# The first convolution of a graph network: its second dense group of a turn gathers its source rows; its counts are still built and stored

### What does this kernel compute?

```python
def conv(h, W, b):
    m = jnp.concatenate([h[dst], h[src], edge_attr], axis=1) @ W + b
    return jax.ops.segment_sum(m, dst, num_segments=n_nodes)
h = jax.nn.relu(conv(x, W1, b1))
h = jax.nn.relu(conv(h, W2, b2))
return conv(h, W3, b3)
```

### What was edited?

In the first pass only position 0 is now multiplied. Position 2 is still counted and its counts are stored as before, but its rows are gathered like those of positions 1 and 3, so a turn has three gathers of 11 indirect DMAs and one multiplication, which runs while position 2 is counted. Nothing is multiplied while position 0 is counted, and no multiplication is left over after the last turn. `data` grows to three slots; the scratch tile `rare_data` becomes an alias of the last one, and the gather into that slot also waits for the products of position 0 of its own turn. Passes 2 and 3 have the same work as before.

```diff
-    LAG = 1 if first else 0
+    gathered = list(range(1, TURN)) if first else POS_P
+    multiplied = [0] if first else list(range(NQ))
+    added_at = {q: (POS_P[-1] if first else POS_E[q] + 1) for q in multiplied}
+    NR, NZ = len(gathered), len(multiplied)
...
-        data = sb("data", [P, len(POS_P), GC, WIDE], BF16)
+        data = sb("data", [P, NR, GC, WIDE], BF16)
-        rare_data = sb("rare_data", [P, GC, WIDE], BF16)
+        rare_data = data[:, NR - 1] if first else sb("rare_data", [P, GC, WIDE], BF16)
...
             with pool.Fori(0, KT) as k:
-                for p, pos in enumerate(POS_P):
+                for p, pos in enumerate(gathered):
                     pool.wait_ge(s_idx[p], k + 1)
                     pool.wait_ge(s_part, k * H + (nth[pos] + 1))
                     gate(pool)
+                    if first and p == NR - 1:
+                        pool.wait_ge(s_part, k * H + (H + 1))
+                        gate(pool)
                     for j in range(GC):
                         pool.indirect_dma_start(
...
-            def dense(k, q, count=True, between={}):
+            def dense(k, q, between):
+                multiply = not first or q - 1 in multiplied
...
-                    for hi in range(i * BLOCKS // GC, (i + 1) * BLOCKS // GC):
+                    for hi in range(i * BLOCKS // GC, (i + 1) * BLOCKS // GC if multiply else 0):
...
-                        mm = pe.matmul(p_z[:, 0:PARTS], adj[:, (q + LAG) % 2, hi, :], hs[:, hi, :],
+                        mm = pe.matmul(p_z[:, 0:PARTS], adj[:, (q - 1 if first else q) % 2, hi, :], hs[:, hi, :],
                                        start=(hi == 0), stop=(hi == BLOCKS - 1))
...
                         if first:
-                            by_window(k, pos, None)
+                            by_window(k, pos, gathered.index(pos) if pos in gathered else None)
...
-            if first:
-                dense(KT, 0, count=False)
-                scatter(KT, 0, KT * H + 1)
...
                                 if i == 2 and pos - 1 in POS_P:
                                     finish(k, pos - 1)
+                                    sum_places(k, pos)
...
-            if first:
-                place_slots(KT, 0)
-                sum_z(KT, 0)
-                finish_dense(KT, 0, KT * H + 1, dense_begin_of(KT, 0))
```

More of the change, by code:

```diff
@@ L693, in conv_pass @@
         sb, ps, sem = chip.scope(ctx)
-        idx = sb("idx", [P, len(POS_P), GC], I32)
-        data = sb("data", [P, len(POS_P), GC, WIDE], BF16)
+        idx = sb("idx", [P, NR, GC], I32)
+        data = sb("data", [P, NR, GC, WIDE], BF16)
         rare_idx = sb("rare_idx", [P, GC], I32)
-        rare_data = sb("rare_data", [P, GC, WIDE], BF16)
+        rare_data = data[:, NR - 1] if first else sb("rare_data", [P, GC, WIDE], BF16)
         rare_hot = sb("rare_hot", [P, GC, P], BF16)
@@ L729, in conv_pass @@
         p_node = ps("p_node", [P, CH])
-        s_idx = [sem(f"s_idx{p}") for p in range(len(POS_P))]
-        s_row = [sem(f"s_row{p}") for p in range(len(POS_P))]
+        s_idx = [sem(f"s_idx{p}") for p in range(NR)]
+        s_row = [sem(f"s_row{p}") for p in range(NR)]
         s_w = sem("s_w")
@@ L803, in far_turns @@
                 for q in range(NQ)])
-        done_with = lambda pos: [q for q, p in enumerate(POS_E) if p + 1 == pos]
-        dense_before = lambda pos: sum(p + 1 < pos for p in POS_E)
+        done_with = lambda pos: [q for q in multiplied if added_at[q] == pos]
+        dense_added_by = lambda pos: sum(added_at[q] <= pos for q in multiplied)
+        copies_before = lambda pos: sum(p < pos for p in POS_E if p not in gathered)
         @block.sync
@@ L869, in _ @@
                     turn(k)
-                sp.wait_ge(s_z, KT * NQ + 1)
+                sp.wait_ge(s_z, KT * NZ + 1)
                 sp.wait_ge(s_kept[0], 16 + 16 * (NE // 2))
@@ L907, in _ @@
         def _(pe):
-            columns = lambda pos: slice(0, WIDE) if pos in POS_P else slice(PARTS, PARTS + EA)
+            columns = lambda pos: slice(0, WIDE) if pos in gathered else slice(PARTS, PARTS + EA)
             def rows_of_edges(pos, slot, j):
@@ L920, in by_feature @@
             def by_feature(n):
-                if hots[n] not in POS_P:
+                if hots[n] not in gathered:
                     return pe.matmul(p_node[0:EA, 2 * P:3 * P], by_place[:, D:], chip.ident[:, :], start=True, stop=True)
@@ L928, in further_products @@
                 for j in range(GC):
-                    if pos not in POS_P:
+                    if pos not in gathered:
                         mm = pe.matmul(to(EA), rare_data[:, j, PARTS:PARTS + EA], rare_hot[:, j, :],
@@ L939, in further_products @@
                                        start=False, stop=False)
-                return with_ea(False, True) if pos in POS_P else mm
+                return with_ea(False, True) if pos in gathered else mm
             def further(k, pos, m, x):
@@ L975, in turn @@
                 n = nth[pos]
-                if pos in POS_P:
-                    pe.wait_ge(s_by_sum, k * len(POS_P) + (POS_P.index(pos) + 2))
+                if pos in gathered:
+                    pe.wait_ge(s_by_sum, k * NR + (gathered.index(pos) + 2))
                 else:
-                    pe.wait_ge(s_by_place, k * NQ + (POS_E.index(pos) + 2))
+                    pe.wait_ge(s_by_place, k + 2)
                 pe.wait_ge(s_added, k * H + (n + 1))
-                pe.wait_ge(s_dense_added, k * NQ + (dense_before(pos + 1) + 1))
+                pe.wait_ge(s_dense_added, k * NZ + (dense_added_by(pos) + 1))
                 pe.wait_ge(s_nodes, k + 1)
@@ L991, in by_window @@
                 if first:
-                    pe.wait_ge(s_by_place, k * NQ + (sum(p < pos for p in POS_E) + 1))
-                pe.wait_ge(s_by_sum, k * len(POS_P) + (sum(p < pos for p in POS_P) + 1))
+                    pe.wait_ge(s_by_place, k + (copies_before(pos) + 1))
+                pe.wait_ge(s_by_sum, k * NR + (sum(p < pos for p in gathered) + 1))
                 gate(pe)
                 products(pos, slot).then_inc(s_part, 1)
-            def dense(k, q, count=True, between={}):
+            def dense(k, q, between):
+                multiply = not first or q - 1 in multiplied
                 for i in range(GC):
                     m = q * GC + i
-                    if count and first:
+                    if first:
                         pe.wait_ge(s_pair, k * EM + (m + 1))
@@ L1014, in dense @@
                         mm.then_inc(s_count, 1)
-                    if i == 0 and first:
+                    if i == 0 and first and multiply:
                         pe.wait_ge(s_adj, k * EM + (q * GC + 2))
@@ L1030, in dense @@
                         between[i]()
-                mm.then_inc(s_z, 1)
+                if multiply:
+                    mm.then_inc(s_z, 1)
             def scatter(k, q, added):
-                pe.wait_ge(s_zs, k * NQ + (q + 1))
-                pe.wait_ge(s_to_window, k * NQ + (q + 1))
-                pe.wait_ge(s_dense_added, k * NQ + (q + 1))
+                pe.wait_ge(s_zs, k * NZ + (q + 1))
+                pe.wait_ge(s_to_window, k * NZ + (q + 1))
+                pe.wait_ge(s_dense_added, k * NZ + (q + 1))
                 pe.wait_ge(s_nodes, k + 1)
@@ L1072, in _ @@
                     if pos in POS_P:
-                        by_window(k, pos, POS_P.index(pos))
+                        by_window(k, pos, gathered.index(pos))
                         if pos == POS_P[-1]:
@@ L1093, in _ @@
                             between[3] = lambda pos=pos: turn(k, pos)
-                        dense(k, POS_E.index(pos), between=between)
-            if first:
-                dense(KT, 0, count=False)
-                scatter(KT, 0, KT * H + 1)
+                        dense(k, POS_E.index(pos), between)
             pe.wait_ge(s_added, KT * H + 1)
-            pe.wait_ge(s_dense_added, KT * NQ + (LAG + 1))
+            pe.wait_ge(s_dense_added, KT * NZ + 1)
             gate(pe)
@@ L1169, in summed @@
                     act.wait_ge(s_added, k * H + 1)
-                    act.wait_ge(s_dense_added, k * NQ + (LAG + 1))
+                    act.wait_ge(s_dense_added, k * NZ + 1)
                 finished_quads(act, quads_of(act, chip.quads, k - 1), stage, summed)
@@ L1177, in _ @@
                 for pos in range(TURN):
-                    if pos in POS_P:
-                        p = POS_P.index(pos)
+                    if pos in gathered:
+                        p = gathered.index(pos)
                         act.wait_ge(s_row[p], k * (16 * GC) + 16 * GC)
@@ L1183, in _ @@
                           .then_inc(s_idx[p], 1)
-                        if pos == POS_P[-1]:
-                            nodes(k)
-                    elif first:
+                    if pos == POS_P[-1]:
+                        nodes(k)
+                    if first and pos in POS_E:
                         q = POS_E.index(pos)
```

(30 more changed lines are left out.)

### What did one profiled run look like?

The page is one execution under the profiler, slowest core; times in us unless marked ns, Lnnn a source line. Parts: engine busy times, 40 slices in busy tenths (PEclk is TensorE's granted clock), DMA queues, the critical chain, the costliest instruction groups (busy, mean ns, idle before and its releaser), DMA issues. The chain is left out here.

```text
span 8695.9 us, 172495 instructions
## 1 busy us (share of the span) xinstructions
PE 7038.5 (81%) x54244; PEld 5713.1 (66%) x54245; DVE 4541.2 (52%) x6264; ACT 2259.8 (26%) x3485; POOL 5748.6 (66%) x5901
## 2 busy tenths in 40 slices
PE   4888888878889789887688788888867887888885
PEld 3666666658788788787566666666656666666664
DVE  6666667642222322222456565666645565666665
ACT  3555555520000000000222222222232222222223
POOL 3555555537777677775477777777737777777773
PEclk9988888878888888888689998989968898889897
DMA  4444444467777777776222222222222222222221
GB/s 155 169 182 171 179 182 170 181 202 266 274 275 255 249 267 276 261 265 225 87 69 68 72 68 69 72 67 72 68 62 68 69 71 69 70 70 68 69 72 60
DMA packets 417558, 1230.75 MB, mean 142 GB/s; under 512 B 122422, under 2 KB 221597, under 8 KB 368847
## 3 DMA queue, kind: packets, MB, share of 16 engines
q1 hardware_dynamic: 217096, 748.78, 24.3%
q0 software_dynamic: 187232, 233.06, 12.5%
q10 hardware_dynamic: 13160, 248.05, 7.1%
HBM read 948.01 MB, written 281.42 MB: 141 GB/s over the span
## 5 line engine op out<-in xcount | busy, mean ns | idle before, releaser
L1831 POOL DMA_INDIRECT data<-q_rows,idx x3328 | 3161.5, 950 | 1159.2 <-issue 1001.1
L901 POOL DMA_INDIRECT data<-h_parts,idx x2508 | 2538.3, 1012 | 1536.0 <-issue 978.6
L1025 PE MATMUL p_z<-hs,adj 128*128 128x192 bf16 x22442 | 2183.5, 257 | 71.8 <-issue 71.4
L1025 PEld LDWEIGHTS p_z<-hs,adj 128*128 128x128 bf16 x22442 | 2000.6, 103 | 350.5 <-issue 152.5
L2033 DVE TENSOR_TENSOR_SCAN run<-reset,run,p_turn 128x1024 f32<-128x1024 bf16 x416 | 974.4, 2342 | 146.1 <-PE p_turn L1898 141.2
L1963 ACT COPY back<-p_back 128x1024 f32<-128x1024 f32 x418 | 423.2, 1013 | 2379.9 <-PE p_back L1851 2379.9
L1124 ACT CAST adj<-p_count 128x1012 bf16<-128x1012 f32 x836 | 900.9, 1103 | 302.4 <-PE p_count L1012 294.8
L570 DVE TENSOR_TENSOR hot<-p_ramp,ends 128x2048 f32<-128x2048 f32 x416 | 950.1, 2284 | 0.5 <-issue 0.4
L1857 PE MATMUL part<-hot,t 128*128 128x128 f32 x6688 | 903.9, 294 | 44.5 <-issue 44.5
L1857 PEld LDWEIGHTS part<-hot,t 128*128 128x128 f32 x6688 | 873.5, 211 | 45.3 <-issue 45.3
L1862 PE MATMUL part<-hot,back 128*128 128x128 f32 x6688 | 815.2, 275 | 0.0
(11 more groups left out here) (305 smaller groups left out, 6617.9 us busy)
## 6 DMA issues: line engine op xcount, KB each, us to landing
adj<-counted SPq DMA_DIRECT2D x304, 1568.0 KB
counted<-adj ACTq DMA_DIRECT2D x76, 3136.0 KB, 9.6
reset<-flags SPq DMA_DIRECT2D x208, 512.0 KB
data<-q_rows,idx POOLq DMA_INDIRECT x3328
data<-h_parts,idx POOLq DMA_INDIRECT x2508
feat<-in_ea_blocks SPq DMA_DIRECT2D x208, 128.0 KB
ea<-in_ea_cols SPq DMA_DIRECT2D x154, 88.0 KB, 1.9
rden<-node_rows SPq DMA_DIRECT2D x50, 256.0 KB
```

Source lines behind the costliest of these rows:

```text
L901: pool.indirect_dma_start(out=data[:, p, j, 0:PARTS], out_offset=None, in_=table[:, :], in_offset=bass.IndirectOffsetOnAxis(ap=idx[:, p, j ...
L1025: mm = pe.matmul(p_z[:, 0:PARTS], adj[:, (q + LAG) % 2, hi, :], hs[:, hi, :], start=(hi == 0), stop=(hi == BLOCKS - 1))
L1831: pool.indirect_dma_start(out=data[:, r, j, :], out_offset=None, in_=q_rows[:, :], in_offset=bass.IndirectOffsetOnAxis(ap=idx[:, r, j:j + ...
```

### How fast was the old version?

| | before |
|---|---|
| time, median of 3 | 8675.51 us |
| the profiled execution: its own time / its span | 8697.7 us / 8695.9 us |
| TensorE matmul busy, whole span | 7038.5 us (81%) |
| GpSimd busy, whole span | 5748.6 us (66%) |
| VectorE busy, whole span | 4541.2 us (52%) |
| ScalarE busy, whole span | 2259.8 us (26%) |
| mean granted TensorE clock | 0.869 |
| gathers of the three convolutions (`data<-h_parts,idx`) | 2508 indirect DMAs, 1012 ns each |
| multiplications with the counts (`p_z<-hs,adj`) | 22442 matmuls |

### What was expected?

GpSimd was to bound the first convolution at 47.6 us a turn against 45.2: +91 us over 38 turns, less 10 us for the last multiplication and a few us in the first turn, about +80 us, 8755 us (8670 to 8810).

### Faster or slower?

Run time stayed within half a per cent, up by 0.26%.

The kernel after takes 8701.6 us (median of 15 runs, 8693.04 to 8708.84), beside 8678.14 us for the kernel before in 15 runs of the same session. The ratio is 1.0026, 95% interval [1.0018, 1.0034]: slower by 23 us. Forecast were 8755 us and a range of 8670 to 8810 us. The direction and the range held; the size, +80 us, was more than three times what was measured.

A forecast was written before the change was run, and what follows sets the result against it.

The forecast's parts named there:

- GpSimd becomes the limit: First convolution: 33 gathers take GpSimd 47.6 us a turn, more than TensorE's 42; queue never empty, TensorE waits for position 2's rows.
- 10 us once for the multiplication that was left over after the last turn: End of the first convolution: the multiplication after the last turn goes too, saving some 10 us once.
- the cost of 33 gathers: First convolution, GpSimd: 1.141 us a gather plus 0.30 us issue, 1.44 us, stretched as often by builds; 33 make 47.6 us.
- growth of the turn: First convolution: a turn goes from 45.2 to 47.6 us, over 38 turns +91 us.
- the turn of before: First convolution of the kernel before: 584 gathers in 1200 us, 22 to a turn, so a turn takes 45.2 us.
- TensorE's side of a turn: First convolution: of 10.4 us of matmuls removed, 3 to 4 us come off TensorE's side, leaving about 42 us.
- The strongest way to the other side: First convolution: stretching doesn't grow, gathers cost 1.25 us, GpSimd needs 41, TensorE's 42 us limits; about 8550 us; faster given 0.15.

### Why was the prediction right in its direction and wrong in its size?

The main cause of the measured +23 us: the third group of 11 gathers in a turn makes GpSimd the limit of the first pass. A turn then takes 46.5 us, where it took 45.4 us, and the multiplication that was taken away had hardly been on the path. In that pass TensorE now waits six times for the third group's rows, 58.1 us together, and before it never waited for rows. Four kernels, which differ in these two pieces of work, show it (turns from the stores of the counts; the last column is the distance from the kernel before in the same session):

| first pass of the kernel | turn | whole kernel | against before |
|---|---|---|---|
| 22 gathers, 2 multiplications (before) | 45.4 us | 8672 to 8678 us | |
| 33 gathers, 1 multiplication (after) | 46.5 us | 8702 us | +23 us |
| 33 gathers, 2 multiplications | 46.2 us | 8704 us | +32 us |
| 22 gathers, 1 multiplication | 44.9 us | 8641 us | -31 us |

With 33 gathers taking the multiplication away is worth nothing: the ratios of the kernels with one and with two to before, 1.0026 and 1.0038, have overlapping intervals. With 22 it is worth 0.4 us a turn and the 10 us after the last turn. The 11 gathers are worth 1.6 us a turn.

**Right: GpSimd becomes the limit.** The prediction said that its queue would never be empty and that TensorE would wait for the rows of the third group. In the trace of after GpSimd waits 3.9 of 1200 us for other engines, against 370.6 us before, which was 14.0 us a turn. Eleven more gathers take 11 x 1.41 = 15.5 us, with issue, so they just don't fit.

**Right: 10 us once for the multiplication that was left over after the last turn.** From the last store of the counts to the start of the second pass it is 41.3 us before and 31.7 us after.

**Wrong, and the term that missed the size: the cost of 33 gathers.** The prediction multiplied the mean of before, 1.44 us with issue, by 33 and had 47.6 us, on the ground that a third gather would be stretched by VectorE's builds as often as the first two. Measured are 46.5 us, 33 x 1.41. Summing over the timeline what each gather takes beyond its usual 0.948 us, the stretching is 4.3 us a turn with 22 gathers (583 of them) and 5.4 us with 33 (849), not 6.5. It grew by a quarter where the gathers grew by half. VectorE's builds of a turn are the same six in both; 98 of 158 overlapped a gather before, and all of them in after (300 to 1500 us), so a part of the cost was paid already. Each of them that meets gathers also costs less, 0.8 us in place of 1.0 us; why was not tried. With the six large builds of a turn left out, the mean gather fell from 1.110 to 0.976 us and the kernel from 8702 to 8547 us, GpSimd still never waiting, which shows where the stretching comes from. The prediction's growth of the turn, 2.4 us, was 1.1 us: over 38 turns 49 us too much of its 80. Of these 1.3 us, 1.1 us are the gathers; the rest is the turn of before, 45.4 us by the stores where the prediction had 45.2. What is left, some 8 us, is within what the later passes differ by from one profiled execution to the next (2344 to 2366 us for the same code), and stays unexplained.

The page "SBUF — State Buffer" of the Trainium skill, section "SBUF: two separate sides", says that VectorE and GpSimd share a port pair, which whichever starts first holds for its whole instruction; for a VectorE operation with two inputs in SBUF it says so only against a GpSimd operation that reads SBUF. Its warning that GpSimd then cannot write a DMA's descriptors is for VectorE's 2-port modes. The builds are operations with two inputs in SBUF (`ramp` and `place`), and the trace shows that a gather, which has its index list in SBUF, is held up by them: one that started 0.12 us after a build of 1.60 us took 2.30 us in place of 0.95. That the port is the reason is the page's account; no run here shows it.

**Wrong, though it did not move the time: TensorE's side of a turn.** The prediction read it off the 85% of TensorE and the 10.4 us of the multiplication, and had about 42 us after it. With position 2 neither gathered nor multiplied the turn took 44.9 us. While position 0 is counted, TensorE, ScalarE and VectorE pass each step around, and VectorE is the slow one: in that stage of after it is busy for 12.0 of 15.6 us (means over the 38 turns, from the first to the last counting matmul), and TensorE waits behind the large builds. TensorE's waits for the small comparisons, 300 to 1500 us, of before and of after:

```profile
PE p_end L1009 <- DVE high_hot L1306: 14.6, 26, 0.6
```

```profile
PE p_end L1018 <- DVE high_hot L1314: 107.0, 125, 1.8
```

TensorE's busy time fell by 124 us in this stretch, and its waits for these comparisons rose by 92 us. The timeline of VectorE in that stage of after (start, duration; four operations that split edge features, the comparison of one step, a large build for a later group, and the comparisons of the next two steps):

```profile
1018.49 0.33 DVE L1223 CAST data<-ea 128x176 bf16<-128x176 f32 x1
1018.85 0.34 DVE L1225 TENSOR_TENSOR ea<-ea,data 128x176 f32<-128x176 f32 x1
1019.23 0.34 DVE L1227 CAST data<-ea 128x176 bf16<-128x176 f32 x1
1019.60 0.34 DVE L1229 TENSOR_TENSOR data<-ea,data 128x176 bf16<-128x176 f32 x1
1019.86 0.50 DVE L1314 TENSOR_SCALAR high_hot<-iota,code 128x1078 f16<-128x1078 f16 x1
1020.27 1.62 DVE L1212 TENSOR_TENSOR hot<-ramp,place 128x1408 bf16<-128x1408 f16 x1
1021.81 0.91 DVE L1314 TENSOR_SCALAR high_hot<-iota,code 128x1078 f16<-128x1078 f16 x2
```

VectorE's next comparison, which TensorE needs, comes 1.5 us after the build began. When those builds were left out, taking the multiplication away was worth 3.1 us a turn instead of 0.4 us (41.5 to 38.4 us). The fall of the granted clock from 0.88 to 0.75, which came with the smaller load, is at most a small part of the reason. With 22 gathers, one multiplication and some 0.5 us of unused matmuls in each counting step of position 0 the clock was 0.90 again; the turn was 44.5 us, where it was 44.9 us without them, and the kernel took 8638 us in place of 8641 us.

**The strongest way to the other side did not come about.** The prediction put it at about 8550 us, if a gather cost its shortest and TensorE's 42 us were the limit. The stretching did grow by less than forecast, but the gather stayed at 1.41 us with issue, and the other side of the turn was 44.9 us. So even with no third group of gathers at all the kernel took 8641 us.

### What carries over to other kernels?

When work moves from one engine to another, bound both sides of a turn by what each engine waits for, and not by a busy share: TensorE was busy 85% of the turn, and 10.4 us of it were worth 0.4 us because a third engine, at 69%, handed it its operands step by step. A penalty that comes from collisions is bounded by the colliding work of the other engine, which stays the same; counted per instruction of one's own it came out too large here (6.5 us for a measured 5.4). An engine that is 55% busy may have no room for half as much again: GpSimd had 14.0 us of the turn left, with issue and stretching counted, and 15.5 us were added.

### What did the runs show of the hardware that was not expected?

- A TensorE that loses work can lose clock as well: with 98 matmuls less in each turn the granted clock of the stage went from 0.88 to 0.75, and the two counting matmuls of a step took 1.03 us at the lower of the two levels (1.2 GHz) where they take 0.59 us at the upper (2.4 GHz). With half of the matmuls put back it was 0.90 again and the turn 0.4 us shorter, in one profiled execution each.
- In the two later passes a gather keeps its shortest length beside builds of the same size. There `hot` is built from a ramp in PSUM (1.62 us for 128x1408), in the first pass from a ramp in SBUF (1.61 us). The windows view of after for a stretch of the second pass has 313 gathers in 295.71 us, 0.945 us each, against 1.110 us in the first pass. Of the gathers from 2000 to 3000 us the 144 that overlap such a build take 0.948 us in the mean; of those from 300 to 1500 us the 180 that overlap a build of `hot` take 1.476 us:

```profile
2000.00:2400.00 400.00, 355.74 (x3486) 327.00 (x3484) 107.37 (x241) 19.76 (x55) 295.71 (x313) 0.87 0.76 272
```

  That the place of the ramp is the reason was not tried by itself: the ramp is also f32 there in place of f16, and VectorE makes no comparisons for a count.
